# One block for setup and layer norm, node products on VectorE, and half of the node rows moved forward

### What is the reference?

```python
xn = (x - mean(x)) / sqrt(var(x) + 1e-5)            # 6250 x 512
h = xn @ W.T                                        # the node rows
e_src, e_dst = h @ a_src, h @ a_dst                 # = xn @ (W.T @ a)
e = leaky_relu(e_src[src] + e_dst[dst], 0.2)        # 100000 edges and a loop per node
alpha = softmax of e over the edges of each dst
gnn = xn + elu(segment_sum(alpha * h[src], dst) + bias)
x = x + gnn + linear_attention(xn)
x = x + mixture_of_experts(layernorm(x))
```

### Which lines change?

The setup block and the layer norm block become one. The x tiles go alone first on SyncE's queue into eight buffers; constants and `wg` are loaded from ScalarE's queue, and `wqkv` (3 MB) is loaded during the look-up block instead, since its space holds the setup's scratch tiles until then. ScalarE normalises the tile. The two projections are VectorE products with a running sum, against `u` as a row that is the same in every partition (made by 32 matmul records of 512 columns). In the same loop TensorE makes `h` for the even tiles, ScalarE copies it and GpSimd adds the bias; the look-up block makes the odd tiles only, in every second round. The steps of the edge ranges stand between the tiles of VectorE's loop. The masks of the look-up are bfloat16.

```diff
+            XB, XR = 8, 4
+            w_nat = fold_w
+            borrowed = wqkv[:].rearrange("p c d -> p (c d)")
...
 # SyncE, front block
+                            for now, *_ in lagged(sp, NT, 8, 1, XB):
+                                if now:
+                                    t, s, i = now
+                                    sp.wait_ge(xn_ready, t + 1)
+                                    sp.dma_start(xb[s][:], a["x"][ds(t * P, P), :]).then_inc(x_in[s], 16)
+                                if now and isinstance(now[0], int) and now[0] == 3:
+                                    sp.dma_start(w_nat[:], a["w_nat"]).then_inc(u_in, 16)
...
 # VectorE, front block
+                            def node_products(t, b, i):
+
+                                s, _ = quarter(b, i)
+                                dve.wait_ge(xn_ready, t + 1 + XB)
+                                hold(dve, e_done, 2 * t + 2 * XR)
+                                nc.vector.scalar_tensor_tensor(unused[0], xn[s][:], 1.0, u_rows[:, 0, :], ALU.mult, ALU.mult, es_n[:, ds(t, 1)]).then_inc(e_done, 1)
+                                nc.vector.scalar_tensor_tensor(unused[1], xn[s][:], 1.0, u_rows[:, 1, :], ALU.mult, ALU.mult, ed_n[:, ds(t, 1)]).then_inc(e_done, 1)
...
+                            behind = {4: tile_extremes, 5: source_parts, 11: early_starts, 12: edge_ranges, 13: visit_counts}
...
-                                    nc.vector.tensor_scalar(xn[s][:], xb[s][:], mv[s][:, 0:1], sd[s][:, 1:2],
-                                                            ALU.subtract, ALU.mult).then_inc(xn_ready, 1)
+                                if back2:
...
+                                    node_products(*back2)
+                                if now and isinstance(now[0], int) and now[0] in behind:
+                                    behind[now[0]]()
...
 # TensorE, front block
+                            for k in range(2):
+                                for j in range(KC):
+                                    last = nc.tensor.matmul(h_ps[k][:], avec_w[:, j, k, :], w_nat[:, j, :], start=(j == 0), stop=(j == KC - 1))
...
+                                if back2 and back2[1] % 2 == 0:
...
+                                    for c in range(KC):
+                                        last = nc.tensor.matmul(h_ps[k][:], hT[k][:, c, :], wg[:, c, :], start=(c == 0), stop=(c == KC - 1))
+                                    last.then_inc(h_done, 1)
...
-                                    for c in range(KC):
-                                        last = nc.tensor.matmul(e_ps[s][:, 0:2], hT[s % 2][:, c, :], u[:, c, :], start=(c == 0), stop=(c == KC - 1))
...
 # ScalarE, front block
+                                    act.dma_start(xn_rows[ds(t * P, P), :], xn[s][:]).then_inc(xn_out[s], 16)
...
+                                    nc.scalar.activation(xn[s][:], xb[b][:], ACT.Identity, bias=sd[b][:, 2:3], scale=sd[b][:, 1:2]).then_inc(xn_ready, 1)
...
+                                        nc.scalar.copy(hT[k][:].rearrange("p c k -> p (c k)"), T_ps[s][:]).then_inc(hT_ready, 1)
...
+                                    nc.scalar.copy(qT[:, :, ds(t * P, P)], T_ps[s][:].rearrange("p (c k) -> p c k", c=KC)).then_inc(xnT_ready, 1)
...
+                                    nc.scalar.copy(hc[:], h_ps[k][:]).then_inc(hc_ready, 1)
...
 # look-up block
-                mask, prod = ([sb(pj, f"{n}{s}", [P, LT, NT]) for s in (0, 1)] for n in ("mask", "prod"))
+                mask = [sb(pj, f"mask{s}", [P, LT, NT], BF16) for s in (0, 1)]
+                prod = [sb(pj, f"prod{s}", [P, LT, NT]) for s in (0, 1)]
...
-                                yield 2 * i + s, s, i, True
+                                yield 2 * i + s, s, i, s == 0
...
+                        sp.dma_start(wqkv[:], a["wqkv"]).then_inc(wqkv_in, 16)
```

More of the change, by code:

```diff
@@ L213, in gps_layer @@
-            lohi_bc = sb(ps, "lohi_bc", [NT, 2, ET])
-            rtmp = sb(ps, "rtmp", [NT, ET])
-            rout = sb(ps, "rout", [NT, 4])
-            rout_i = lin_i[0:NT, 0:2]
[L217 to L318, removed]
-                        step.done(nc.vector.tensor_copy(lin_i[0:NT, 1:2], rout[:, 3:4]))
-                        dve.wait_ge(u_done, 1)
-                        nc.vector.tensor_copy(u[:].rearrange("p c o -> p (c o)"), u_ps[:, 0:2 * KC]).then_inc(ints, 1)
@@ new lines, in borrow @@
+            def borrow(rows, words):
+                at = next(spare_words)
+                return borrowed[0:rows, at:at + words]
+            lohi_bc = borrow(NT, 2 * ET).rearrange("p (k e) -> p k e", k=2)
+            rtmp = borrow(NT, ET)
+            lin_i = borrow(ROWP, EP // ROWP).bitcast(I32)
+            src_words = borrow(ROWP, EP // ROWP)
+            lin_s = src_words.bitcast(I32)
+            lin_lo = borrow(ROWP, EP // ROWP // 2).bitcast(BF16)
+            dst_words = borrow(P, ET)
@@ new lines, in gps_layer @@
+            dst_i = dst_words.bitcast(I32)
+            lohi_sb = sb(pj, "lohi_sb", [ROWP, 2, RT])
+            rout = sb(pj, "rout", [NT, 4])
+            rout_i = lin_i[0:NT, 0:2]
+            XB, XR = 8, 4
+            hT = [sb(pj, f"hxnT{s}", [P, KC, P]) for s in (0, 1)]
+            hb = [sb(pj, f"hb{s}", [P, D]) for s in (0, 1)]
+            gbias = sb(pj, "gbias", [P, D])
+            h_ps = [psum(pj, f"h_ps{s}") for s in (0, 1)]
+            off_ps = psum(pj, "off_ps")
+            front_sems = []
@@ new lines, in psem @@
+            def psem(name):
+                front_sems.append(pj.enter_context(nc.semaphore(name)))
+                return front_sems[-1]
+            cst_in, u_in, dst_in, src_in, wg_in, wqkv_in, temp_in = (psem("s_" + n) for n in ("cst_in", "u_in", "dst_in", "src_in", "wg_in", "wqkv_in", "temp_in"))
+            ints, saved, r_loaded, tri, u_done, e_done = (psem("s_" + n) for n in ("ints", "saved", "r_loaded", "tri", "u_done", "e_done"))
+            h_out = [sem(f"h_out{s}") for s in (0, 1)]
@@ L339, in gps_layer @@
-                    x_in = [sem(f"x_in{s}") for s in range(XR)]
-                    xn_out = [psem(f"xn_out{s}") for s in range(XR)]
-                    bn_ready, mv_ready, rstd_ready, xn_ready, T_done, xnT_ready, xnT_kept, e_done, e_kept = (psem("n_" + n) for n in (
-                        "bn_ready", "mv_ready", "rstd_ready", "xn_ready", "T_done", "xnT_ready", "xnT_kept", "e_done", "e_kept"))
+                    avec_w = qT[:, :, (NT - 2) * P:NT * P].rearrange("p c (o k) -> p c o k", o=2)
@@ new lines, in gps_layer @@
+                    hc = sb(nm, "hc", [P, D])
+                    unused = [es_col[:, 0:D], es2_col[:, 0:D]]
+                    T_ps = [psum(nm, f"T_ps{s}") for s in range(XR)]
+                    x_in = [sem(f"x_in{s}") for s in range(XB)]
+                    xn_out = [psem(f"xn_out{s}") for s in range(XR)]
+                    bn_ready, mv_ready, rstd_ready, nm_ready, xn_ready, T_done, xnT_ready, hT_ready, h_done, hc_ready, hb_ready = (psem("n_" + n) for n in (
+                        "bn_ready", "mv_ready", "rstd_ready", "nm_ready", "xn_ready", "T_done", "xnT_ready", "hT_ready", "h_done", "hc_ready", "hb_ready"))
@@ L343, in gps_layer, with quarter, pair @@
+                    def quarter(s, i):
+                        return s % XR, XB // XR * i + s // XR
+                    def pair(s, i):
+                        return s // 2 % 2, XB // 2 * i + s // 2, XB // 4 * i + s // 4
                     with nc.Block() as block:
@@ L345, in _ @@
                         def _(sp):
-                            sp.sem_inc(xn_ready, XR)
-                            for s in range(XR):
-                                sp.sem_inc(xn_out[s], 16)
-                            for now, _, _, _, back4 in lagged(sp, NT, XR, 1, XR):
+                            sp.sem_inc(xn_ready, XB)
+                            for now, *_ in lagged(sp, NT, 8, 1, XB):
                                 if now:
@@ L358, in _ @@
+                            sp.wait_ge(saved, 48)
+                            sp.wait_ge(temp_in, 16)
                             for s in range(XR):
                                 sp.wait_ge(xn_out[s], 16 * (len(range(s, NT, XR)) + 1))
+                            sp.wait_ge(h_out[0], 16 * (NT // 4 + 2))
+                            sp.wait_ge(h_out[1], 16 * (NT // 4 + 1))
                         @block.gpsimd
                         def _(pool):
-                            for t, s, i in tiles(pool, NT, XR):
-                                pool.wait_ge(mv_ready, t + 1)
-                                pool.wait_ge(xn_ready, t + 1)
-                                nc.gpsimd.tensor_tensor(sd[s][:, 0:1], mv[s][:, 1:2], C["ln_eps"], ALU.add).then_inc(rstd_ready, 1)
-                                pool.wait_ge(rstd_ready, 2 * t + 1)
-                                nc.gpsimd.tensor_tensor(sd[s][:, 1:2], sd[s][:, 0:1], C["minus_half"], ALU.pow).then_inc(rstd_ready, 1)
+                            pool.sem_inc(hb_ready, 1)
```

(174 more changed lines are left out.)

133 lines of the change are left out of this document (66 added, 67 removed).

### What does the profiler show before the change?

One profiled execution on the slowest core, in us unless ns is written; L12 is line 12 of the kernel. 1 busy time (PEld: TensorE's weight loads), 2 busy tenths in 40 slices (PEclk: granted clock), 3 DMA queues, 4 the chain that ended last, 5 costly groups with the idle time before them and its releaser, 6 DMA issues. The chain is left out here.

```text
span 3337.1 us, 68681 instructions
## 1 busy us (share of the span) xinstructions
PE 2749.3 (82%) x12166; PEld 1487.7 (45%) x12167; DVE 2119.1 (64%) x5197; ACT 1633.7 (49%) x4365; POOL 1746.3 (52%) x1592
## 2 busy tenths in 40 slices
PE   4979947899999677877777888888888883799996
PEld 4945524555666222222233333333333332577774
DVE  4557778888876334455445555555556556588887
ACT  2545554443333344455445555555555552466764
POOL 1245522233332466666556566656666664466674
PEclk9999977999999799999999999999999995899998
DMA  5635521122221455666666666666666666377775
GB/s 201 211 119 163 163 65 40 57 71 67 75 75 60 127 161 166 178 182 178 179 177 180 182 195 194 189 194 193 198 198 193 191 204 229 76 126 124 128 125 90
DMA packets 217512, 494.14 MB, mean 148 GB/s; under 512 B 44771, under 2 KB 57429, under 8 KB 216312
## 3 DMA queue, kind: packets, MB, share of 16 engines
q0 software_dynamic: 100592, 320.33, 36.7%
q1 hardware_dynamic: 116871, 173.29, 16.5%
HBM read 400.11 MB, written 93.27 MB: 148 GB/s over the span
## 5 line engine op out<-in xcount | busy, mean ns | idle before, releaser
L986 POOL DMA_INDIRECT rows<-h_rows,idx x954 | 968.6, 1015 | 658.7 <-issue 274.6
L1100 PE MATMUL acc_ps<-rows,W 128*128 128x512 f32 x1908 | 1046.2, 657 | 308.1 <-DMA rows<-h_rows,idx 183.1
L1100 PEld LDWEIGHTS acc_ps<-rows,W 128*128 128x128 f32 x1908 | 321.9, 199 | 972.9 <-issue 748.9
L1025 ACT ACTIVATE e_pos<-pqb,es_col 128x128 f32<-128x128 f32 x954 | 373.5, 391 | 243.7 <-issue 210.6
L1197 DVE TENSOR_TENSOR e_top<-e_pos,e_neg 128x384 f32<-128x384 f32 x318 | 174.5, 557 | 362.2 <-ACT e_neg L1026 235.4
L1026 ACT ACTIVATE e_neg<-pqb,es_col 128x128 f32<-128x128 f32 x954 | 368.9, 387 | 25.8 <-issue 24.9
L1203 DVE SCALAR_TENSOR_TENSOR W<-window,dst_col,e_top 128x128 f32<-128x128 f32 x954 | 280.9, 347 | 157.7 <-issue 81.1
L1020 ACT COPY idx<-src_col 128x2 int32 x477 | 81.0, 186 | 516.0 <-SPq L969 263.2
L702 POOL TENSOR_TENSOR k_sum<-k_sum,kb 128x512 f32<-128x512 f32 x49 | 65.6, 1339 | 409.7 <-ACT kb L811 409.7
L863 PE MATMUL n_ps<-kb,fold_w 128*128 128x512 f32 x392 | 196.0, 647 | 80.9 <-ACT kb L811 80.9
L1581 POOL DMA_INDIRECT out<-y,idx_add x105 | 168.7, 1607 | 124.1 <-issue 55.3
(11 more groups left out here) (257 smaller groups left out, 4407.2 us busy)
## 6 DMA issues: line engine op xcount, KB each, us to landing
lo_row<-src_lo SPq DMA_DIRECT2D x102, 256.0 KB, 3.3
rows<-h_rows,idx POOLq DMA_INDIRECT x954
xb<-in_x SPq DMA_DIRECT2D x49, 256.0 KB, 3.0
xn_rows<-xn SPq DMA_DIRECT2D x49, 256.0 KB, 3.0
h_rows<-hb SPq DMA_DIRECT2D x49, 256.0 KB, 2.1
fold_w<-in_x SPq DMA_DIRECT2D x49, 256.0 KB, 2.5
fold_w<-xn_rows SPq DMA_DIRECT2D x49, 256.0 KB, 2.9
res_rows<-fold_w SPq DMA_DIRECT2D x49, 256.0 KB, 2.9
```

The costliest lines, as they stand in the source:

```text
L986: nc.gpsimd.indirect_dma_start(G[j][:], None, h_rows, bass.IndirectOffsetOnAxis(ap=idx[:, j:j + 1], axis=0)).then_inc(row_in[j], 16)
L1025: nc.scalar.activation(e_pos[:, half, j, :], pqb[s][:, 0, :], ACT.Exp, bias=es_col[:, ds(at_tile + (half * HT + j), 1)])
L1100: nc.tensor.matmul(acc_ps[s][:], W[:, j, :], G[j][:], start=(opens and j == 0), stop=(j == VT - 1), skip_group_check=True).then_inc(row_us ...
```

### What were the times without the change?

| what | value |
|---|---|
| median of 3 runs | 3341.33 us (3329.29 to 3348.56) |
| profiled execution, its time | 3338.93 us |
| its span in the trace | 3337.1 us, 68681 instructions |
| busy over the span | TensorE 2749.3 us (82%), VectorE 2119.1 (64%), GpSimd 1746.3 (52%), ScalarE 1633.7 (49%) |
| granted TensorE clock, mean | 0.942 |
| first instruction of the look-up block | about 177 us |
| `bn_stats` on VectorE, 128x512 (L378) | 690 ns each |
| a VectorE product of three operands, 49x816 (L284) | 1059 ns |
| a ScalarE copy of 128x512 (L421) | 618 ns each |
| a mask on VectorE, 128x392 (L558) | 598 ns each |
| DMA in the first 20 us | 364 GB/s |

### What happened to the run time?

Change in run time: +0.62%.

The kernel with the change takes 3357.73 us (median of 20 runs), the kernel before, timed beside it, 3335.03 us: a ratio of 1.0062, 95% interval 1.0048 to 1.0076. The change makes the kernel 0.6% slower, where 3311 us and a gain of 0.9% were forecast.

A forecast was written before the change was run, and what follows sets the result against it. TensorE was taken to bound both changed loops. From 3341 us, 22 less in the look-up loop, 9 less in the front and 1 more at the look-up's head gave 3311 us, 3287 to 3333 in 8 of 10 cases.

The forecast's parts named there:

- the price of the two rounds: Look-up loop: 4.75 us with a node row, about 3.8 us without; some 25 rounds save about 0.9 us each, 22 us.
- the chain of one-hot and look-up: Look-up rounds without a node row: GpSimd's one-hot of 2.84 us, the look-up behind it and a signal, about 3.8 us.
- TensorE bounds both loops: Layer norm and look-up blocks: TensorE sets the pace, repeating every 2.45 us and every 4.75 us before the change.
- 5.9 us a pair of tiles: Front: two transposes of 1.09 us and one node row of 3.68 us on TensorE, up to this time per pair.
- the forecast of 142 + 6 us for the loop: Front: about 142 us of TensorE over 49 tiles, some 6 us for VectorE's range steps, beginning at about 20 us.
- The head of the look-up block: Start of the look-up block: the last range steps add 1 or 2 us, counted as 1 in the sum.
- The bfloat16 masks: Look-up block: they take VectorE's time only, which has slack there; no term in the sum.
- The stated way to a slower kernel: Front: ScalarE's ordered work or VectorE's products make about 4 us a tile, ending near 216 us, kernel about 3360; slower: 0.08.
- the terms forecast at -22, -9 and +1 us: Look-up loop 22 us less, front ending near 168 us instead of 177, 9 less, head of the look-up 1 more.

### Why was the prediction wrong?

**The main cause: the look-up loop lost TensorE work and with it TensorE's clock.** The prediction saw that the loop was bound by TensorE at 4.75 us a round, took the node row out of every second round, and put the round without one at 3.8 us by GpSimd's one-hot and the look-up behind it: 22 us less in all. It took every TensorE duration from a loop in which that engine never paused. In the changed loop it pauses twice per pair of rounds, 1.88 us for ScalarE's one-hot and 0.67 us for GpSimd's; the granted clock falls from 2.4 to 1.2 GHz in the second pause, and the next look-up takes 1.18 us instead of 0.78, the next node row 4.68 instead of 3.68. That is 1.4 us in each of 24 pairs, 33 us. A pair takes 10.24 us where two full rounds took 9.5, and the loop grew from 250.1 to 262.4 us, 12.2 of the 23.3 us by which the span grew.

Two runs show it from both sides. With 1.96 us of matmuls that nobody reads put into the first pause of each pair, the clock stayed at 2.4 GHz, the pair fell to 8.86 us, and the kernel was 0.44% faster than before (ratio 0.9956, 0.9938 to 0.9973) instead of 0.62% slower. And the old kernel with half of its node rows left out was 0.51% slower (1.0034 to 1.0068), with the same pair of 10.24 us.

The Trainium skill has a section on this, "HAM oscillation — how this bites in real kernels" on the page "TensorE: Matmul & The Clock Gate": in a kernel whose matmuls wait for a load in each pass of a loop the clock drops in that wait, and every pass starts slow. The traces agree that the clock falls and comes back in each pass: 0.50 of full speed from 307.3 to 310.3 us, once per pair. But here the waits are for one-hots and shorter than the load's waits there, 1.88 and 0.67 us, and the clock fell in the shorter one.

**The step that failed is the price of the two rounds, 4.75 us with a node row and 3.8 us without one, both at a clock that never falls; the chain of one-hot and look-up that the forecast put into the second was the right one.** At full clock, in the run with the filling matmuls, the round with a node row (counted between the ends of the look-ups of GpSimd's one-hots) took 4.75 us, as forecast, and the round without one 4.11 us against 3.8: the chain has one more signal, 0.35 us from the end of a look-up to the start of GpSimd's one-hot. The loop then takes 231.1 us, 19.0 less than before, beside the 22 forecast. At the fallen clock the same two rounds took 5.74 and 4.50 us.

**"TensorE bounds both loops" did not hold in the new front.** The forecast paced it by TensorE at 5.9 us a pair of tiles, a sum of rows whose times overlap. TensorE can do a pair in 4.92 us, as the run with VectorE's two products cut to 64 of 512 columns shows; with the full products VectorE is busy 45.31 of 50 us, and a pair takes about 5.5 us (from 100 to 122 us of the span). That run ended the front at 164.78 us instead of 183.37. The 24 pairs took 147.2 us (first node row at 27.27, last at 174.48): VectorE's range steps, forecast at 6 us, cost about 13 on top of its pace (an estimate: 46.6 us for the six pairs they stand in, less six of 5.6). So the forecast of 142 + 6 us for the loop came out nearly right by luck, on the wrong engine, with two errors that cancel. What the sum missed is at its two ends: the matmuls for u ended at 25.4 us and the first node row began at 27.3, not 20, since `w_nat` landed only at 16.4 us and 9 us of matmuls followed; and 8.9 us passed from the start of the last node row to the next block, for its matmuls, a copy, the bias add and the store. The front ended 6.4 us later than before instead of 9 us earlier.

**The head of the look-up block was priced at 1 us and grew by 4.9.** The forecast counted VectorE's last range steps, which took about 1 us, and overlooked that the 3 MB of mixer weights, loaded at the start of the kernel before, are now loaded just as GpSimd waits to start its first one-hot: the gap there went from 7.21 to 11.47 us, and back to 7.05 us with the load issued later. That run (one execution) gave the gain back in the loop, since the load then held up the look-up's own rows.

**The bfloat16 masks** were taken to cost and give nothing, and that held: the median of a mask was 558 ns, and 559 ns in float32 in the old kernel with half of its node rows left out, which has the same rounds. The mean rose from 597 to 734 ns, since in the new loop a mask falls together with the start of GpSimd's one-hot. VectorE had time for it; the pair was 10.24 us with float32 masks too.

**The stated way to a slower kernel**, a front of 4 us a tile by ScalarE's order of work or by VectorE's products, with its end at 216 us and a time of about 3360 us, did not come about. VectorE's products did set the front's pace, but at 5.5 us a pair of tiles, and the front ended at 183.37 us. That the kernel took 3357.73 us, near that figure, is a coincidence. In sum the terms forecast at -22, -9 and +1 us came out at +12.2, +6.4 and +4.9: 23.5 us, which is the difference of the two spans (23.3 us).

### What carries over to other kernels?

Work taken off a saturated TensorE is worth its full-clock price only if what is left keeps the engine from pausing; where a loop gets waits between its matmuls, price the bursts behind them at the lower clock too (here 1.18 us instead of 0.78 for a look-up), and compare with the same loop with filling matmuls before giving up on the change. When one block takes over the work of others, sum every engine's work per tile, not only that of the engine that was the bound, and count the start and the drain of the pipeline as terms of their own. A large load moved into a later stage can hold up what starts there, as GpSimd's first one-hot here: look for what waits at that moment.

### What did the runs show that was not expected?

- Unread matmuls that make a kernel faster: 4 records of 512 columns per pair took the pair from 10.24 to 8.86 us, 8 records to 9.64.
- VectorE's products of two tiles stretch while GpSimd adds two tiles. A product of 128x1 that takes 142 ns (median) took 1.16 us from 100.17 to 101.33 us, ending as GpSimd's add of 100.05 to 101.31 ended; a product of 128x512 took 1.33 us instead of 0.69. GpSimd's small power step, which makes 1/sqrt of the variance, stretched too, from a median of 555 ns before to 894 ns, and was at 549 ns with the two products of the front cut to 64 of 512 columns. The Trainium skill ("VectorE: DVE Perf Modes", section "Two Vector instructions with no wait between them") says in a note to its model that the second SBUF read of a Vector instruction with two SBUF inputs is shared with GpSimd, which fits. For the masks of the look-up the moment counted: two masks that began 0.25 us after the start of a one-hot on GpSimd took 1.76 us, and two that began 1.0 us after it took 1.03, though the one-hot runs for 2.84 us. The type of the mask did not count: in the old kernel with half of its node rows left out, two float32 masks took 1.83 us when they began 0.18 us after the one-hot, 1.03 when they began 0.99 us after it, and 1.04 when they began 0.45 us before it, where the one-hot took 3.22 us.
